# Splitting each casting load of a graph adjacency into two loads of half the columns

**Profile.** How to read it: one execution, slowest core, us unless ns; L and a number is a source line. 1 busy time by engine, 2 the same in 40 slices (tenths; PEclk the granted TensorE clock), 3 DMA queues, 4 the chain that set the end, 5 groups by cost and what they waited for, 6 DMA issues and landing times. The chain is left out here.

```text
span 989.5 us, 21976 instructions
## 1 busy us (share of the span) xinstructions
PE 879.3 (89%) x9529; PEld 738.3 (75%) x9529; DVE 701.2 (71%) x1261; ACT 621.4 (63%) x943; POOL 29.1 (3%) x47
## 2 busy tenths in 40 slices
PE   3389998799999999963999999999999995799996
PEld 2289997699995445423999999999999995444442
DVE  6277896499985000088999999999999994155555
ACT  4377676478783000086989898989898894334342
POOL 1211110000000000000000000000000000000000
PEclk9789998999999999985999999999999998799998
DMA  9699999921011010030001102010201001722420
GB/s 139 77 127 107 107 113 135 122 51 44 12 54 44 0 43 22 22 87 33 2 18 35 33 19 50 3 50 3 50 3 50 18 18 44 210 74 83 142 91 25
DMA packets 70655, 58.35 MB, mean 59 GB/s; under 512 B 8040, under 2 KB 66976, under 8 KB 70560
## 3 DMA queue, kind: packets, MB, share of 16 engines
q0 software_dynamic: 17024, 16.79, 18.2%
q1 hardware_dynamic: 53536, 40.18, 14.5%
HBM read 92.56 MB, written 14.72 MB: 108 GB/s over the span
## 5 line engine op out<-in xcount | busy, mean ns | idle before, releaser
L861 PE MATMUL hacc<-xh,uw 128*128 128x129 f16 x6144 | 367.3, 221 | 23.7 <-ACT uw L782 23.4
L861 PEld LDWEIGHTS hacc<-xh,uw 128*128 128x128 bf16 x6144 | 359.8, 98 | 31.6 <-ACT uw L782 27.3
L782 ACT ACTIVATE uw<-uw,kb 128x512 int16<-128x512 bf16 x512 | 327.6, 711 | 45.4 <-DVE uw L808 34.3
L609 PE MATMUL bank<-hx,w 128*128 128x129 f32 x2048 | 236.8, 280 | 28.7 <-DVE w L506 28.7
L609 PEld LDWEIGHTS bank<-hx,w 128*128 128x128 f32 x2048 | 236.2, 197 | 29.2 <-issue 16.6
L808 DVE TENSOR_TENSOR uw<-m16c,nrow 128x2048 bf16<-128x2048 uint16 x192 | 234.2, 1220 | 5.8 <-DMA nrow<-row_d 3.0
L506 DVE SCALAR_TENSOR_TENSOR w<-rel,scal,mask 128x1024 f32<-128x1024 f32 x128 | 163.0, 1281 | 50.2 <-ACT rel L325 30.8
L325 ACT ACTIVATE rel<-rrow,scal 128x1024 f32<-128x1024 f32 x128 | 156.3, 1237 | 65.9 <-DVE w L506 52.4
L616 PE MATMUL bank<-mask,h 128*128 128x512 fp8e4 x512 | 111.2, 379 | 0.0
L616 PEld LDWEIGHTS bank<-mask,h 128*128 128x128 f16 x512 | 50.2, 98 | 59.5
L817 DVE TENSOR_SCALAR uw<-uw,kb 128x512 int16<-128x512 bf16 x256 | 84.3, 350 | 4.5
(11 more groups left out here) (138 smaller groups left out, 508.0 us busy)
## 6 DMA issues: line engine op xcount, KB each, us to landing
mask<-in_adj_t POOLq DMA_DIRECT2D x32, 512.0 KB, 40.0
att_d<-att SPq DMA_DIRECT2D x64, 96.0 KB, 2.2
ag<-att_d SPq DMA_DIRECT2D x8, 768.0 KB, 6.4
hg<-h_d SPq DMA_DIRECT2D x16, 256.0 KB, 4.7
nrow<-row_d SPq DMA_DIRECT2D x8, 384.0 KB, 3.8
xs<-in_x SPq DMA_DIRECT2D x8, 256.0 KB, 4.1
rrow<-r_d SPq DMA_DIRECT2D x4, 512.0 KB, 9.0
xg<-in_x SPq DMA_DIRECT2D x4, 512.0 KB, 10.4
```

Of the source, the lines that this page charges most:

```text
L609: last = pe.matmul(acc[c % 2][it // PER][:, at:at + F1], w[:, k % SLW, it * P:(it + 1) * P], hx[:, j, 0:F1], start=j == 0 and it % PER == ...
L782: act.activation(uw[:, k, jt, :].bitcast(I16), uw[:, k, jt, :], ACT.Relu, bias=kb[:, k, j:j + 1]).then_inc(va_done, 1)
L861: last = pe.matmul(acc[c % 2][:, it, k * F1:(k + 1) * F1], uw[:, k, jt, it * P:(it + 1) * P], xh[:, k, j, part, :], start=j == 0 and k == ...
```

**Timings so far.**

| what | value |
|---|---|
| measured, median of 3 | 991.3 us (990.38 to 991.72) |
| the profiled execution | 991.38 us, span 989.5 us |
| busy share: TensorE / VectorE / ScalarE / GpSimd | 89% / 71% / 63% / 3% |
| mean granted TensorE clock | 0.954 of full |
| TensorE on the first layer's products (line 609) | 236.8 us, x2048, 280 ns each |
| adjacency transfers | 32 of 512 KB written, median 40.0 us from issue to landing |
| issue of one by GpSimd | 0.74 us |
| three issues in a row | at 99.42, 104.43 and 109.38 us |
| store of x1 / of h1 up to 300 us, median to landing | 4.0 us (x3) / 3.2 us (x3) |
| ScalarE's `rel` waiting for `rrow` | 13.5 us, once |
| last `w` of VectorE starts | 294.6 us |

**Task.**

```python
h = jnp.maximum(_layernorm(x, axis=-1), 0.0)
h = h @ W.T
scores = a_src[None, :] + a_dst[:, None]          # 4096 x 4096
mask = (adj > 0)
s = jnp.where(scores > 0, scores, 0.2 * scores) * mask
e = jnp.exp(s - jnp.max(s, axis=1, keepdims=True)) * mask
out = (e / (jnp.sum(e, axis=1, keepdims=True) + 1e-08)) @ h
x = x + jax.nn.elu(out)
...
# second layer: h = relu(layernorm(x)); node_support = (adj without its diagonal) @ h;
# three attention heads over the same adjacency; two GRU cells; x = x + their sum
```

**Modification.** Each transfer of 1024 columns of a group is issued as two of 512 columns, one after the other, on the same queue and the same semaphore; the counts that GpSimd and VectorE wait for are doubled. The order of blocks and groups, the bytes and all else stay. `CW` is 512 and `CW1` is 1024.

```diff
         def load_mask(pool, n):
             c, g = divmod(n, G1)
             if c:
-                pool.wait_ge(adj_in[g], 16 * c)
-            pool.dma_start(mask[:, g * JG1:(g + 1) * JG1, c * CW1:(c + 1) * CW1],
-                           adj_v[:, g * JG1:(g + 1) * JG1, c * CW1:(c + 1) * CW1]).then_inc(adj_in[g], 16)
+                pool.wait_ge(adj_in[g], 32 * c)
+            for k in range(2 * c, 2 * c + 2):
+                pool.dma_start(mask[:, g * JG1:(g + 1) * JG1, k * CW:(k + 1) * CW],
+                               adj_v[:, g * JG1:(g + 1) * JG1, k * CW:(k + 1) * CW]).then_inc(adj_in[g], 16)
...
                         if j % JG1 == 0:
-                            v.wait_ge(adj_in[j // JG1], 16 * (c + 1))
+                            v.wait_ge(adj_in[j // JG1], 32 * (c + 1))
```

**Predicted.** From 50 to 300 us TensorE was taken as the limit, stopping only for transfers delayed by the adjacency stream. Gains of 4.5 + 7.3 + 1.5, about 13 us, gave 978 us, 8 in 10 between 970 and 989.

**Effect.** Run time went down by 1.6%.

The kernel takes 975.36 us after the change (median of 4 runs, 974.90 to 976.82) against 991.51 us before on the same chip (median of 4). The ratio is 0.984, 95% interval 0.9823 to 0.9857: 1.6% faster, 16.2 us. The profiled execution after took 974.90 us, with a span of 973.0 us.

What follows compares the result with a forecast made beforehand.

Steps and rivals of the forecast that it cites:

- The delay per packet: Stores and reload under the adjacency stream: each packet waits for one adjacency packet; halving it saves 4.5 to 5 us per transfer.
- The stops: TensorE's waits behind the x1 store (4.92 us) and the h1 store and x reload (7.30 us): nearly and wholly gone.
- The row factors: ScalarE's 13.5 us wait for the first row factors shrinks by 1 to 2 us; 1.5 us counted in the sum.
- The sum of 13 us: Whole gain forecast: 4.5 us first stop, 7.3 us second stop, 1.5 us row factors.
- The price of smaller packets: Adjacency stream slows by perhaps a tenth, within its slack; GpSimd's doubled issuing (0.74 us each) is off the path.
- The way to the slow side: A half-size packet still costs 0.17 us; stream needs about 346 us, becomes the limit, kernel near 1060 us; slower: 0.12.

**Why the prediction was right.**

The forecast was 978 us (970 to 989); 975.4 us was measured, 16.2 us less than before. The main cause is shown from both sides: the adjacency stream's packets stand in front of those of the other queue, and at half the size the x1 store, the h1 store and the reload of x take about a third less time. With this TensorE's two stops of 4.92 and 7.30 us disappear. Split into as many transfers, but by rows, so that packets stay at 4 KB, the kernel took 990.3 us, as before. With 2 KB packets in the old number of transfers it took 977.8 us. With 4 KB packets and a tile of its own for h1, so that the path does not wait for these transfers, it took 975.4 us.

**The delay per packet: right in what it loses, not in its size.** The prediction spread the 16.5 us of a transfer over the 64 packets that it has on an engine, 0.26 us each, as if each waited for one adjacency packet, and took 0.07 to 0.08 us off each, 4.5 to 5 us a transfer. Measured: the adjacency packet fell from 0.169 to 0.096 us, and the transfers from 16.34, 16.75 and 16.94 us to 11.55, 11.57 and 11.59, that is by 4.8 to 5.4 us. With 1 KB packets (0.059 us) the two stores took 9.42 and 9.10 us. The packets counted in the midst of the h1 store show the one for one: 435 of the stream and 436 of the store in 5 us before, 575 and 567 in 4 us after, 746 and 743 in 3.5 us with 1 KB packets. That is 0.184, 0.113 and 0.075 us for one of each, and the steps of 0.071 and 0.038 us are those of the adjacency packet, 0.073 and 0.037. The 0.26 us was too large, mostly because it spread the start over the packets: in the first 3 us after its issue the h1 store moved no packet, with 4, 2 and 1 KB alike, so that this part did not shrink. The Trainium skill, "DMA: Bandwidth & Descriptors", section "Queues, rings and completion order", says that an engine takes turns between queues by packets, each of typically 9 to 17 descriptors. The trace agrees with equal turns, by these counts, but shows no sign of several of its packets in a row: from 167 to 176 us of the kernel before, the distances between the starts of the sync queue's packets, over all engines, pile up at multiples of about 0.19 us, the time of one pair. The measurement decides, with packets as the profile counts them.

**The stops: right, but for a small one.** The prediction let the first nearly and the second wholly disappear. Of the first, only a gap of 0.17 us in the weight loads is left, with no stop of the matmuls, and the second does not occur: the reload arrives at 178.37 instead of 195.34 us. A stop of 1.09 us at 211.34 us is new. The second block's x1 store now goes out at 197.18 us, when the stream is still running, and not at 214.15 us, when it is over; normalising waited for it until 207.96 us, and the next `rel`, `w` and matmul behind it. The prediction did not ask what an earlier schedule would run into.

**The row factors: right as a wait, too large in the sum.** ScalarE's first wait for the row factors was expected to shrink by 1 to 2 us, and 1.5 us of it was counted as gain. The wait fell from 13.53 to 12.40 us, but the products begin only 0.63 us earlier (51.62 instead of 52.25 us). That is small beside the spread of the kernels with 4 KB packets, which begin them at 52.25, 52.64 and 53.10 us.

**The clock: left out.** The sum of 13 us priced the stops by their idle time only. After each, TensorE was granted 0.50 of its clock (1.2 GHz) from 158 to past 162 us and from 197 to 201 us, with 11 or 12 matmuls in 2 us instead of 20. Without them it is granted 1.00 from 62 us on, and the 2,048 matmuls of the products take 232.4 instead of 236.8 us. The Trainium skill, "TensorE: Matmul & The Clock Gate", section "Part 1: The HAM clock gate (the "warmup" mystery)", has these two levels and lets recent activity of the engine choose; this trace agrees, with 0.50 behind both stops and 1.00 behind the stop of 1.09 us. Measured sum: 4.92 + 7.30 - 1.09 = 11.13 of stops, 4.4 of clock, 0.63 at the start: 16.16 us, against 16.05 us by which the next stage begins earlier. So the sum of 13 us fell 3 us short by leaving out 4.4 us; that the miss was not larger is luck, since 1.5 instead of 0.63 us at the start and the new stop, left out too, hid part of it.

**The price of smaller packets: nearly absorbed.** The stream was expected to slow by "perhaps a tenth", within its slack. The packets' total engine time rose by 14% (0.0964 x 2 against 0.169), but GpSimd's issues, which follow the landings, come about every 5.09 us for a group of four tiles (85.16 to 115.68 us, six groups) instead of every 4.93 (84.73 to 114.28 us). The stream ends some 5 us later: from 200 to 205 us its queue moved 24 packets before, and 734 after. The new stop lies behind this later end; whether it would be there without it is not shown. From 45 to 300 us VectorE waits only 0.23 us for the mask. The way to the slow side, a packet that costs the same at half the size, is refuted by 0.096 us; GpSimd issues for 48.1 instead of 24.3 us, and no wait on the path is put down to it.

**What to carry to other kernels.**

A bulk stream that is itself ahead of its readers can still cost time: look for small transfers of other queues that take several times longer while it runs, and ask who waits for them. Then either make the stream's packets smaller, as long as its pace hardly falls, or free the waiting instruction with a second buffer; here each gave about 16 us. To see whether packets take turns, count those of both queues in a stretch inside the small transfer. Price a stop of TensorE with the slower matmuls behind it, here 4.4 us on 12.2 us of stops.

**What the hardware showed that was not expected.**

Packet times of the casting queue do not add up to the pace of the stream. From 62 to 153 us, the queue of the kernel before, and of the kernel after (packets, MB, share of 16 engines):

```profile
q0 software_dynamic: 9431, 9.37, 109.0%
```

```profile
q0 software_dynamic: 18074, 8.98, 118.6%
```

The shares are above 100%, so packets of one engine overlap, the more so the smaller they are; 0.169 and 0.096 us are how long a packet takes, not how long it keeps the engine from others. In that stretch 4% less of the adjacency was moved, though its engine time per byte, over the whole execution, rose by 14%.
